# Value product of a causal attention in two column tiles, and routing weights spread by one float32r matmul instead of a float32 one

## The edit

In the causal attention the 16 heads are dealt to four quads of 32 output rows. A head's stationary tile is 128 by 64 instead of 128 by 128, and its output goes to 64 rows of a bank; two heads, one for the upper and one for the lower 64 rows, are issued one after the other, first their two products of 256 columns, then their two of 128 columns. The row sums are then moved by four ScalarE copies of 32 rows instead of two of 64, the division takes four VectorE products of 32 rows instead of two of 64, the values are copied in four pieces instead of two, and the six steps of the next front are put before pairs 1, 3, 6, 9, 11 and 15 of 16 instead of before heads 3, 6, 10, 14, 19 and 27 of 32. In the experts part the routing weights are split into a rounded part (rows 0 to 15) and a rest (rows 32 to 47), so that one float32r matmul over 64 rows takes the place of a float32 one over 128; ScalarE writes the rounded part, and a new VectorE subtraction the rest.

```diff
-    HALF = H // 2
-    STEP = P + HD
-
-    FRONT_AT = {3: 0, 6: 1, 10: 2, 14: 3, 19: 4, 27: 5}
+    QUAD = P // 4
+    QUADS, PER = 4, QUAD // HD
+    STEP = 2 * QUAD + HD
+
+    FRONT_AT = {1: 0, 3: 1, 6: 2, 9: 3, 11: 4, 15: 5}
...
-        vm = st.sbuf("vm", [P, TPC, 2, HALF * STEP])
+        vm = st.sbuf("vm", [P, TPC, QUADS, PER * STEP])
...
-                nc.gpsimd.memset(heads_v[:, :, 0, :, P // 2:P // 2 + HD], 1.0)
-                nc.gpsimd.memset(heads_v[:, :, 1, :, 0:HD], 1.0)
+                for quad in range(QUADS):
+                    at = (1 - quad % 2) * QUAD
+                    nc.gpsimd.memset(heads_v[:, :, quad, :, at:at + HD], 1.0)
...
                     act.wait_ge(v_ready, c + 1)
                     v = bank[5][:, :].rearrange("p (t h d) -> p t h d", t=TPC, h=H)
-                    nc.scalar.activation(heads_v[:, :, 0, :, 0:HD], v[:, :, 0:HALF, :], ACT.Copy)
-                    nc.scalar.activation(heads_v[:, :, 1, :, P // 2:P // 2 + HD], v[:, :, HALF:H, :],
-                                         ACT.Copy).then_inc(v_copied, 1)
+                    for quad in range(QUADS):
+                        at = quad % 2 * QUAD
+                        op = nc.scalar.activation(heads_v[:, :, quad, :, at:at + HD],
+                                                  v[:, :, quad * PER:(quad + 1) * PER, :], ACT.Copy)
+                    op.then_inc(v_copied, 1)
...
                     act.wait_ge(ctx_ready, c + 1)
-                    nc.scalar.activation(rsum[0:P // 2, :], bank[6][P // 2:P, :], ACT.Copy)
-                    nc.scalar.activation(rsum[P // 2:P, :], bank[7][0:P // 2, :], ACT.Copy).then_inc(rsum_ready, 1)
+                    for quad in range(QUADS):
+                        op = nc.scalar.activation(rsum[quad_rows(quad), :], bank[6 + quad % 2][quad_rows(quad ^ 1), :],
+                                                  ACT.Copy)
+                    op.then_inc(rsum_ready, 1)
...
-                    lo, hi = slice(0, P // 2), slice(P // 2, P)
-                    nc.vector.tensor_tensor(rsum[lo, :], bank[6][lo, :], rsum[lo, :], ALU.mult)
-                    ch.wait(ch.mark(nc.vector.tensor_tensor(rsum[hi, :], bank[7][hi, :], rsum[hi, :], ALU.mult)))
+                    for quad in range(QUADS):
+                        rows = quad_rows(quad)
+                        op = nc.vector.tensor_tensor(rsum[rows, :], bank[6 + quad % 2][rows, :], rsum[rows, :], ALU.mult)
+                    ch.wait(ch.mark(op))
...
-                    for n in range(SEQ * H):
-                        b, h = divmod(n, H)
-                        if h == 0:
+                    for n in range(SEQ * H // 2):
+                        b, m = divmod(n, H // 2)
+                        if m == 0:
                             pe.wait_ge(masked, c * ALL + (b + 1) * UNITS)
                         if not last and n in FRONT_AT:
-                            if n == 3:
+                            if n == 1:
                                 pe.wait_ge(exp_done, (c + 1) * ALL)
                             front(FRONT_AT[n], c + 1)
-                        g, j, half, i = h // J, h % J, h // HALF, h % HALF
-                        first = probs[b][:, (g // 2) * J + j, (g % 2) * S:(g % 2 + 1) * S]
-                        second = probs[b][:, 8 + (g // 4) * J + j, (g % 4) * P:(g % 4 + 1) * P]
-                        nc.tensor.matmul(bank[6 + half][:, b * S:(b + 1) * S], vm[:, 2 * b, half, i * P:(i + 1) * P],
-                                         first, start=b == 0 and i == 0, stop=False)
-                        mm = nc.tensor.matmul(bank[6 + half][:, b * S + P:(b + 1) * S],
-                                              vm[:, 2 * b + 1, half, i * P:(i + 1) * P], second,
-                                              start=False, stop=b == SEQ - 1 and i == HALF - 1)
+                        i, e = divmod(m, 2)
+                        first, final = b == 0 and i == 0, b == SEQ - 1 and i == PER - 1
+                        for half in range(2):
+                            quad = 2 * half + e
+                            h = quad * PER + i
+                            g, j = h // J, h % J
+                            nc.tensor.matmul(bank[6 + e][half * 2 * QUAD:(half + 1) * 2 * QUAD, b * S:(b + 1) * S],
+                                             vm[:, 2 * b, quad, i * 2 * QUAD:(i + 1) * 2 * QUAD],
+                                             probs[b][:, (g // 2) * J + j, (g % 2) * S:(g % 2 + 1) * S],
+                                             start=first, stop=False)
+                        for half in range(2):
+                            quad = 2 * half + e
+                            h = quad * PER + i
+                            g, j = h // J, h % J
+                            mm = nc.tensor.matmul(bank[6 + e][half * 2 * QUAD:(half + 1) * 2 * QUAD, b * S + P:(b + 1) * S],
+                                                  vm[:, 2 * b + 1, quad, i * 2 * QUAD:(i + 1) * 2 * QUAD],
+                                                  probs[b][:, 8 + (g // 4) * J + j, (g % 4) * P:(g % 4 + 1) * P],
+                                                  start=False, stop=final)
                     mm.then_inc(ctx_ready, 1)
...
+        REST = 32
+        marks = st.sbuf("marks", [P, PAIRS, 2, INTER])
...
-                nc.gpsimd.affine_select(out=expand[:, :, :, :], in_=expand[:, :, :, :], compare_op=ALU.not_equal,
-                                        fill=1.0, base=0, pattern=[[-2, PAIRS], [-1, 2], [0, INTER]],
-                                        channel_multiplier=1).then_inc(const_step, 1)
+                for row in (0, REST):
+                    nc.gpsimd.affine_select(out=marks[:, :, :, :], in_=marks[:, :, :, :], compare_op=ALU.not_equal,
+                                            fill=1.0, base=-row, pattern=[[-2, PAIRS], [-1, 2], [0, INTER]],
+                                            channel_multiplier=1).then_inc(const_step, 1)
+                    pool.wait_ge(const_step, 4 if row == 0 else 5)
...
-                    nc.scalar.activation(combT[s][0:E, :], front_ps[0:E, :], ACT.Copy).then_inc(combT_copied, 1)
+                    nc.scalar.activation(combT[s][0:E, :].bitcast(FP32R), front_ps[0:E, :], ACT.Copy).then_inc(combT_high, 1)
...
+                    elif step == PAIRS:
+                        dve.wait_ge(combT_high, c + 1)
+                        nc.vector.tensor_tensor(combT[s][REST:REST + E, :].bitcast(FP32R), front_ps[0:E, :],
+                                                combT[s][0:E, :], ALU.subtract).then_inc(combT_copied, 1)
...
+                dve.wait_ge(const_step, 5)
+                split_high(nc, marks[:, :, :, :], expand[:, :, :, :]).then_inc(expand_ready, 1)
                 split_high(nc, w[:, :], w_high[:, :]).then_inc(w_high_ready, 1)
                 ch = chain(0)
-                for step in range(7):
+                for step in range(STEPS):
                     front(step, 0, 0, ch)
...
-                pe.wait_ge(const_step, 4)
+                pe.wait_ge(expand_ready, 1)
...
-                        nc.tensor.matmul(wts[:, :], expand[:, p, :, :].rearrange("e a i -> e (a i)"),
-                                         combT[s][:, :], start=True, stop=True).then_inc(inner_ready, 1)
+                        nc.tensor.matmul(wts[:, :], expand[0:2 * REST, p, :, :].rearrange("e a i -> e (a i)").bitcast(FP32R),
+                                         combT[s][0:2 * REST, :].bitcast(FP32R), start=True, stop=True).then_inc(inner_ready, 1)
```

More of the change, by code:

```diff
@@ L808, in l1_attention, with quad_rows @@
         heads_v = vm[:, :, :, :].rearrange("p t f (i w) -> p t f i w", w=STEP)
+        def quad_rows(quad):
+            return slice(quad * QUAD, (quad + 1) * QUAD)
         with nc.Block() as block:
@@ L2499, in l3_ffn @@
         combT_ready = st.sem("combT_ready")
+        combT_high = st.sem("combT_high")
         combT_copied = st.sem("combT_copied")
+        expand_ready = st.sem("expand_ready")
         inner_ready = st.sem("inner_ready")
@@ L2519, in _ @@
             def _(pool):
-                nc.gpsimd.memset(expand[:, :, :, :], 0.0).then_inc(const_step, 1)
+                nc.gpsimd.memset(marks[:, :, :, :], 0.0).then_inc(const_step, 1)
                 for s in two:
@@ L2538, in _ @@
                 act.sem_inc(silu_ready, 2)
-                act.wait_ge(const_step, 4)
+                act.wait_ge(const_step, 5)
                 def route(c, s):
```

## What the kernel has to compute

```python
# layer 1, attention
    scores = jnp.einsum('bhqd,bhkd->bhqk', q, k) * scale
    causal = jnp.triu(jnp.full((t, t), -jnp.inf, dtype=scores.dtype), k=1)
    attn = jax.nn.softmax(scores + causal, axis=-1)
    ctx = jnp.einsum('bhqk,bhkd->bhqd', attn, v_c)
    out = jnp.einsum('bhtd,od->bhto', ctx, W_O)
...
# layer 3, experts (T tokens, E = 16, INTER = 64)
    comb = jnp.zeros((T, E), x.dtype).at[jnp.arange(T)[:, None], idx].add(weights)
    h1 = jnp.einsum('td,eid->tei', xf, w1)
    h3 = jnp.einsum('td,eid->tei', xf, w3)
    h = jax.nn.silu(h1) * h3
    y = jnp.einsum('tei,edi,te->td', h, w2, comb)
    z = jax.nn.silu(xf @ ws1.T) * (xf @ ws3.T) @ ws2.T
    return (y + z).reshape(Bx, Sx, D)
```

## The kernel as it stood

| | before |
|---|---|
| time, median of 2 runs | 6688.19 us (6688.15 to 6688.23) |
| the profiled execution | 6696.64 us, span 6694.7 us |
| PE (TensorE matmul) busy | 5272.0 us, 79% of the span |
| DVE (VectorE) busy | 3467.3 us, 52% |
| ACT (ScalarE) busy | 2390.6 us, 36% |
| POOL (GpSimd) busy | 1389.5 us, 21% |
| causal attention of layer 1, 1510 to 2560 us | PE 987.16, DVE 482.91, ACT 441.86, POOL 242.54 us busy in 1050 us, granted clock 0.96 |
| experts of layer 3, 6120 to 6690 us | PE 515.39, DVE 355.49, ACT 115.43, POOL 15.10 us busy in 570 us, granted clock 0.99 |

### One profiled run, no edit

How to read it: one execution, slowest core, us unless ns; L and a number is a source line. 1 busy time by engine, 2 the same in 40 slices (tenths; PEclk the granted TensorE clock), 3 DMA queues, 4 the chain that set the end, 5 groups by cost and what they waited for, 6 DMA issues and landing times. The chain is left out here.

```text
span 6694.7 us, 74855 instructions
## 1 busy us (share of the span) xinstructions
PE 5272.0 (79%) x22780; PEld 3153.9 (47%) x22780; DVE 3467.3 (52%) x7115; ACT 2390.6 (36%) x3915; POOL 1389.5 (21%) x1995
## 2 busy tenths in 40 slices
PE   7988889879999997699999860000387999997998
PEld 4444445546656565466666640000144555554554
DVE  5565656554444444311111369999534444445665
ACT  4555556414444442244554320000023444442221
POOL 2222222222121212011111115555302000000000
PEclk8988989879999996799999765555697999998999
DMA  1000000000000000000000030000100000000000
GB/s 45 1 1 1 1 1 1 2 3 0 0 0 0 0 0 29 0 0 0 0 0 0 33 130 0 0 0 0 38 13 10 0 0 0 0 0 11 0 0 25
DMA packets 16328, 57.58 MB, mean 9 GB/s; under 512 B 2128, under 2 KB 2384, under 8 KB 15184
## 3 DMA queue, kind: packets, MB, share of 16 engines
q1 hardware_dynamic: 16208, 56.11, 2.2%
HBM read 34.61 MB, written 21.50 MB: 8 GB/s over the span
## 5 line engine op out<-in xcount | busy, mean ns | idle before, releaser
L1951 PE MATMUL l2o_ps<-l2o_o,l2a_w 128*128 128x512 f32 x32 | 17.6, 678 | 831.8 <-DMA l2o_o<-l2a_o_scratch 817.4
L1467 PE MATMUL l1f_ps<-l1f_w_hg,l1f_w 128*128 128x512 f32 x1152 | 517.4, 592 | 0.0
L1391 DVE SCALAR_TENSOR_TENSOR l1f_wy<-l1f_ps,l1f_w,l1f_gs 128x512 f32<-128x512 f32 x128 | 96.1, 751 | 679.9 <-PE l1f_ps L1467 679.9
L1286 ACT ACTIVATE l1f_w_hg<-l1f_ps,l1f_w 128x512 f32<-128x512 f32 x576 | 384.9, 693 | 74.2 <-PE l1f_ps L1467 62.2
L1951 PEld LDWEIGHTS l2o_ps<-l2o_o,l2a_w 128*128 128x128 f32 x32 | 5.9, 206 | 842.2 <-DMA l2o_o<-l2a_o_scratch 818.2
L517 POOL TENSOR_TENSOR l0a_ga<-l0a_ga,l0a_y 128x512 f32<-128x512 f32 x128 | 169.2, 1322 | 797.7 <-ACT l0a_ga L430 660.3
L1467 PEld LDWEIGHTS l1f_ps<-l1f_w_hg,l1f_w 128*128 128x128 f32 x1152 | 218.1, 189 | 218.3 <-issue 207.3
L1131 PE MATMUL l1a_ps<-l1a_probs,l1a_vm 128*128 128x256 f32 x1024 | 309.1, 384 | 0.0
L1813 ACT ACTIVATE l2r_prod<-l2r_v 128x128 f32 (+1 forms) x64 | 27.9, 438 | 761.7 <-DVE l2r_states L1803 696.3
L970 DVE TENSOR_REDUCE l1a_mx<-l1a_ps 128x2 f32<-128x512 f32 (+1 forms) x384 | 232.3, 679 | 91.4 <-PE l1a_ps L1073 91.4
L2414 PE MATMUL l3a_ps<-l3a_qe,l3a_key 128*128 128x512 f32 x512 | 264.8, 599 | 16.5 <-ACT l3a_negT L2238 16.5
(11 more groups left out here) (506 smaller groups left out, 12524.5 us busy)
## 6 DMA issues: line engine op xcount, KB each, us to landing
x<-in_x SPq DMA_DIRECT2D x1, 4096.0 KB, 12.2
l2a_v_scratch<-l2p_v SPq DMA_DIRECT2D x16, 256.0 KB, 2.0
l2a_q_scratch<-l2p_q SPq DMA_DIRECT2D x16, 256.0 KB, 2.3
l2a_k_scratch<-l2p_k SPq DMA_DIRECT2D x16, 256.0 KB, 2.6
l2r_k<-l2a_k_scratch SPq DMA_DIRECT2D x8, 512.0 KB, 8.1
l2r_v<-l2a_v_scratch SPq DMA_DIRECT2D x8, 512.0 KB, 13.4
l2r_q<-l2a_q_scratch SPq DMA_DIRECT2D x8, 512.0 KB, 15.6
l2a_o_scratch<-l2r_q SPq DMA_DIRECT2D x8, 512.0 KB, 4.9
```

The lines of the kernel that those rows point to most:

```text
L1286: nc.scalar.activation(hg[:, e % 2, j, :], bank[j][:, :], ACT.Gelu_apprx_tanh, bias=b1[:, e, j:j + 1]).then_inc(hg_ready, 1)
L1467: mm = nc.tensor.matmul(bank[4 + e % 2][:, :], w2[:, e, j, :], hg[:, e % 2, j, :], start=j == 0, stop=j == FT - 1)
```

## Timing with the edit

Change in run time: -1.1%.

| | before | changed |
|---|---|---|
| time, median of 2 runs | 6688.19 us | 6617.64 us (6617.05 to 6618.23) |
| ratio | | 0.9891, 95% interval 0.9862 to 0.992 |
| span of the profiled execution | 6694.7 us | 6615.4 us |
| PE busy | 5272.0 us | 5122.9 us |
| DVE busy | 3467.3 us | 3497.4 us |

What follows compares the result with a forecast made beforehand. TensorE was taken to bound both places. Savings of 69 us in the causal attention and 37 us in the experts part summed to 106 us (1.6%), giving 6582 us, with a range of 6540 to 6625 us.

Steps and rivals of the forecast that it cites:

- A pair takes about 0.72 us: Causal attention, value products: a pair of heads takes about 0.72 us instead of 1.31 us.
- New waits of 4 us in the chain and 0.8 us at the front's first step: Causal attention, next chunk's front: five pairs cannot cover it, so TensorE newly waits about 4 us, plus 0.8 us.
- A saving of 4 us a chunk and 9 us in the last: Causal attention: 4 us left for each of 15 chunks and 9 us in the last, about 69 us.
- The clock, named only as a way to the other side: TensorE: new waits lower its granted clock; with small copies on the path, gains vanish, about 6690 us; no own chance.
- 0.6 us a chunk for longer copies of the row sums and values: Causal attention: the longer row-sum and value copies take some 0.6 us of each chunk's saving.
- The spread of the routing weights falls from 0.86 to 0.23 us: Experts part: the spread's product takes 0.23 us instead of 0.86 us as float32, 82 us in all.
- the 37 us of the forecast: Experts part: the whole saving expected there, 40 us less 3 us of setup.
- The two parts of that forecast: Experts part: about 2.5 us a chunk, 40 us gained, and 3 us lost to setup.
- The ranking steps gain nothing: Experts part: in the ranking steps, four of nine, VectorE itself comes last and nothing moves.
- The 82 us named for all 128 spreads: Experts part: TensorE time saved in all by spreads of 0.23 us instead of 0.86 us.

## Review

### Why the prediction was right in direction and too high in size

**What happened.** The change made the kernel 70.6 us faster (6688.19 to 6617.64 us, ratio 0.9891), within the stated 6540 to 6625 us but near its upper end, where 6582 us had been named. By the stage lengths of the traces the causal attention gave 51.1 us (69 expected) and the experts part 25.1 us (37 expected); these are a few us more in sum than the medians give, as the traced execution of the kernel before was a longer one.

**The main cause, and why it is so much less than TensorE gave up.** Two heads in two column tiles cost 0.65 us where two heads one after the other cost 1.31 us. That frees 0.66 us for each of 256 pairs, 169 us. Less than a third of it became time, because the value products were also what TensorE did while the next chunk's front went through VectorE, ScalarE and GpSimd step by step, and that chain hardly got shorter: from the mean squares to the key spread it took 9.7 us, against 10.5 us before. TensorE now waits 0.78, 1.56 and 2.45 us at three points of it in each of 15 chunks, 72 us in all. Two cuts show that behind the mean squares the chain bounds: six small VectorE operations of the chain left out made the stage 24.8 us shorter in the changed kernel (1076.3 to 1051.5 us) and 0.0 us in the kernel before (1127.4 us both times); and 1.1 us a chunk of TensorE's value products left out there changed the stage of the changed kernel by 0.1 us. Ahead of the mean squares TensorE itself still bounds, as it waits for nobody in the 11.9 us before them.

**The steps of the prediction.**

- *A pair takes about 0.72 us.* It took 0.65 us. The price had been read from another stage's column-tiled products, whose 16 instructions came with their own first and last gaps; the halves run fully side by side. This freed 10.5 us a chunk instead of 9.4 us, and the gain was no larger all the same.
- *New waits of 4 us in the chain and 0.8 us at the front's first step.* Measured 4.0 (1.56 and 2.45 us) and 0.78 us. This step, the one that halved the forecast, was right.
- *A saving of 4 us a chunk and 9 us in the last.* The 4 us are the term that was mis-sized. From the first key spread of the stage to the last, fifteen periods, it took 1018.4 us before (1487.7 to 2506.1 us) and 979.7 us after (1480.8 to 2460.5 us): 38.7 us or 2.6 us a chunk, where 60 us had been forecast. From the first value product to the key spread a chunk took 29.7 us before (1999.49 to 2029.16 us in that trace) and 26.0 us after (1974.13 to 2000.17 us), 3.6 us gained; 1.0 us was given back from the key spread on. The stage's end gave 8.5 us, close to the 9 us of the forecast, and its start 3.9 us that nobody had counted; 3.4 us of these are the smaller tile of values, whose zeroing by GpSimd took 3.9 instead of 7.4 us.
- *Nothing for the change of tile width.* No term of the sum stood for it. In each chunk's stretch between the variance sums and the mean squares, where TensorE waits for nobody, five heads' worth of products fewer should have saved 3.3 us, and 2.3 us were saved (14.13 to 11.87 us, the same in eight chunks of each trace). A step of the front, whose tile has 128 columns, started 0.32 us after the value product before it, whose tile has 64, and held the next for 0.58 us, against 0.22 and 0.43 us between tiles of equal width. That makes about 1.0 us a chunk, 15 us in all; it is an estimate from these rows, and no run tested it alone.
- *The clock, named only as a way to the other side.* It has a price and belonged in the sum, at 12 us or less in the causal attention. After the wait of 2.45 us the granted clock was at 0.51, the lower of its two levels (1.2 of 2.4 GHz), for about 3 us, where it had been at 1.00 ahead of the mean squares, and the key spread took 6.55 instead of 5.2 us. The Trainium skill ("TensorE: Matmul & The Clock Gate", Part 1) says that the array runs at half rate by default and that activity releases it; the trace agrees as far as it shows the two levels and the fall behind a wait. With that wait filled by products nobody reads the key spread ran at full clock, yet the stage fell by only 1.6 us, as a later low stretch grew; with a second place filled too the clock was 1.00 throughout and the stage 12.1 us shorter. So the clock takes 12 us of the changed kernel's causal attention. The change's own share is smaller and stays open: the clock was at the lower level for about 75 us of the fifteen chunks before the change and 106 us after it (an estimate from windows of 1 us). In the experts part the granted clock fell too, from 0.99 to 0.95; what that costs was not measured.
- *0.6 us a chunk for longer copies of the row sums and values.* With the clock held up, the key spread still took 5.61 us against 5.2 us, with a wait of 0.24 us for ScalarE in it, so about 0.4 us reached TensorE. On ScalarE the copies cost more: from the first copy of row sums to the first copy of the key spread 3.07 instead of 1.76 us.
- *The spread of the routing weights falls from 0.86 to 0.23 us.* It did not: from the float32r product before it to the float32 product behind it there were 0.75 us, against 1.09 us before the change and 0.46 us by the forecast, so 0.34 us were saved and not 0.63 us. The product had been given only 64 of 128 rows. With the same product over all 128 rows, the added ones zero, the distance was 0.47 us and the stage took 562.0 instead of 576.3 us, that is 39.4 us less than before the change, which is close to the 37 us of the forecast. The two parts of that forecast came out so: from VectorE's first product with the spread to its last the stage took 547.1 us before, 521.2 us after and 507.1 us with 128 rows, so 25.9 and then 40.0 us were saved where 40 us had been counted, and the longer setup cost 0.6 us, not 3 us. The Trainium skill ("TensorEngine Tiling (Array Packing)", Key Properties) has a rule that fits: "Changing tiling mode (not just tile) drains the TensorE". The runs agree, with 0.28 us for the way from 128 rows to 64 and back; that it is a drain and not another cost of the change is not shown by them.
- *The ranking steps gain nothing.* Right: in them VectorE still waits 0.22 us for its own previous operation, as before, and not for the spread. (The 82 us named for all 128 spreads are 81 us by the forecast's own prices; nothing rests on it.)

The sum thus had the right waits, and the right bound behind the mean squares, and missed two prices on TensorE, each of which hangs on what stands next to the product and not on the product: the clock behind a wait, and the change of the tile's size, in rows in the experts part and in columns in the causal attention. The stated range held the time with 7 us to spare, and half of that are the 3.9 us at the stage's start that had not been counted, which is luck.

### What to carry to other kernels

When an engine's work also covers another chain, price the saving as the lesser of the work freed and the slack of the chain; a cut of the chain in the kernel before, worth 0.0 us here, tells nothing of what the same cut is worth after, 24.8 us. A product that is made smaller in rows than its neighbours can cost more than the full one, so compare the starts of the three products and not the duration of the middle one; do the same where tiles of 64 and 128 columns alternate. Put the clock into the sum where a change makes waits of some microseconds in TensorE's stream, and judge a remedy by the length of the stage, since the low stretch may only move.

### What the runs showed of the hardware that had not been expected

- A low stretch of the clock can move. Filling a wait of 2.45 us brought the clock behind it from 0.51 to 1.00, and the low stretch some 20 us later grew from one window of 3 us at 0.52 to three at 0.59, 0.50 and 0.78. By windows of 1 us this stretch was of the longer kind, about twice the shorter one, in 12 of the 15 full chunks; in the changed kernel in none, in the kernel before in 6.
- The same wait does not always lower the clock. In the changed kernel with its chain cut, a key spread behind a wait of just that length ran at full speed, 15 products in 3.41 us:

```profile
1983.64 3.41 PE L1062 MATMUL l1a_ps<-l1a_kpart,l1a_selk 128*128 128x512 bf16 x15 [2.45 <-DVE l1a_kpart L968]
```

- A step of 128-column products between value products of 64 columns cost 0.25 us more than between tiles of 128 columns (0.32 and 0.58 us instead of 0.22 and 0.43 us).
- A float32r product of 512 columns over 128 rows is followed by its successor after 0.23 us, one over 64 rows between neighbours of 128 rows starts 0.33 us after its predecessor and holds its successor for 0.42 us.
- Two float32 products into different column halves cost no more than one into all columns: 0.43 us for 256 columns and 0.22 us for 128, for the pair.
